# NF4 quantiser by pairs of codes, with its units and the weights' low parts placed anew, in a two-layer attention and FFN kernel

## What was changed

A unit's 16 codes are taken as 8 pairs: seven ramps and steps give the middle of the pair, and the side within the pair comes from a sign and three Prelu folds on ScalarE, which give half the distance of the pair's codes, and closing operations on VectorE. A unit has 7 + 4 operations on ScalarE and 7 + 3 on VectorE, where it had 15 and 15. The units are placed anew: 34 in the front (24 before), 12 in attention (8), 8 beside the heads (12) and 11 beside the FFN (21). In the joined stage the weights' low parts are subtracted by VectorE from PSUM and no longer by GpSimd from a second ScalarE copy; the hidden low parts go from GpSimd to VectorE too, and of the ring's low parts VectorE takes every second instead of every fourth. VectorE's steps of the joined stage run one slot later than ScalarE's, and norms, finishes, stores and loads there lag by two slots; the steps end 4 and 10 slots earlier.

```diff
-def exact_step(a, b):
-
-    d = np.float32(b - a)
-    for c in (d, np.nextafter(d, np.float32(9)), np.nextafter(d, np.float32(-9))):
-        if np.float32(a + c) == b:
-            return float(c)
-    raise AssertionError
-
-STEPS = [exact_step(a, b) for a, b in zip(CODE[:-1], CODE[1:])]
-NS4 = len(STEPS)
+def steps_between(values):
+
+    at, steps = np.float32(values[0]), []
+    for goal in values[1:]:
+        d = np.float32(goal - at)
+        near = (d, np.nextafter(d, np.float32(9)), np.nextafter(d, np.float32(-9)))
+        best = min(near, key=lambda c: abs(float(np.float32(at + c)) - float(goal)))
+        steps.append(float(best))
+        at = np.float32(at + best)
+    return steps
+
+MIDS, CUTS = BOUNDS[0::2], BOUNDS[1::2]
+STEPS = steps_between(MIDS)
+NP4 = len(STEPS)
+FOLDS = [(1.0, -0.021310321986675262, -1.037769079208374), (1.0, -0.1317858248949051, -4.437220573425293),
+         (0.21557743847370148, -0.1695622205734253 * 0.21557743847370148, -3.5628702640533447)]
+HALF = 0.02236413210630417
 SHARP = 2.0 ** 40
+TINY = 1e-30
+SIGNS = NP4 + len(FOLDS)
+NS4 = NP4 + len(FOLDS) + 2
+NA4, ND4 = NP4 + len(FOLDS) + 1, NP4 + 3
 
 
...
         self.normed = event("nf_normed")
         self.above_done = event("nf_above_done")
-        self.stepped = event("nf_stepped", 2 * NS4)
+        self.stepped = event("nf_stepped", 2 * ND4)
...
@@ -209,29 +223,55 @@
                            ALU.mult).then_inc(self.normed.sem, 1)
 
     def above_scalar(self, act, n, s, steps, width=D):
+        w = slice(0, width)
+        x, fold = self.raw[:, s, w], self.above[:, 1, w]
         for j in steps:
-            if j == 0:
-                act.wait_ge(self.normed.sem, self.normed.done(n))
-            act.wait_ge(self.stepped.sem, n * NS4 + (j - 1 + 2 * NS4))
-            act.activation(self.above[:, (s + j) % 2, 0:width], self.raw[:, s, 0:width], ACT.Relu,
-                           bias=self.sharp[:, j:j + 1], scale=SHARP).then_inc(self.above_done.sem, 1)
+            f = j - NP4 - 2
+            if j < NP4:
+                if j == 0:
+                    act.wait_ge(self.normed.sem, self.normed.done(n))
+                    act.wait_ge(self.stepped.sem, n * ND4 + ND4 + NP4)
+                elif j == 1:
+                    act.wait_ge(self.stepped.sem, n * ND4 + 2 * ND4)
+                else:
+                    act.wait_ge(self.stepped.sem, n * ND4 + 2 * ND4 + j - 1)
+                act.activation(self.above[:, j % 2, w], x, ACT.Relu,
+                               bias=self.sharp[:, j:j + 1], scale=SHARP).then_inc(self.above_done.sem, 1)
+            if f == 0:
+                act.wait_ge(self.stepped.sem, n * ND4 + 2 * ND4 + NP4 + 1)
+                act.activation(x, x, ACT.Sign, bias=self.sharp[:, SIGNS:SIGNS + 1]).then_inc(self.above_done.sem, 1)
+            if f >= 0:
+                scale, _, slope = FOLDS[f]
+                if f:
+                    act.wait_ge(self.above_done.sem, n * NA4 + NP4 + 1 + f)
+                act.activation(fold, fold if f else self.val[:, s, w], ACT.Prelu, bias=self.sharp[:, NP4 + f:NP4 + f + 1],
+                               scale=scale, alpha=slope).then_inc(self.above_done.sem, 1)
 
     def step_vector(self, dve, n, s, steps, before, width=D):
-
+        w = slice(0, width)
+        x, v, fold = self.raw[:, s, w], self.val[:, s, w], self.above[:, 1, w]
         for j in steps:
-            v = self.val[:, s, 0:width]
-            above = self.above[:, (s + j) % 2, 0:width]
-            dve.wait_ge(self.above_done.sem, n * NS4 + (j + 1))
-            if j == 0:
-                dve.wait_ge(self.stored[s], before * 16 + 16)
-                dve.tensor_scalar(v, above, STEPS[0], float(CODE[0]), ALU.min, ALU.add).then_inc(self.stepped.sem, 1)
-            else:
-
-                dve.wait_ge(self.stepped.sem, n * NS4 + (j + 2 * NS4))
-                dve.scalar_tensor_tensor(v, above, STEPS[j], v, ALU.min, ALU.add).then_inc(self.stepped.sem, 1)
+            if j < NP4:
+                above = self.above[:, j % 2, w]
+                dve.wait_ge(self.above_done.sem, n * NA4 + (j + 1))
+                if j == 0:
+                    dve.wait_ge(self.stored[s], before * 16 + 16)
+                    dve.tensor_scalar(v, above, STEPS[0], float(MIDS[0]), ALU.min, ALU.add).then_inc(self.stepped.sem, 1)
+                else:
+                    dve.wait_ge(self.stepped.sem, n * ND4 + (j + 2 * ND4))
+                    dve.scalar_tensor_tensor(v, above, STEPS[j], v, ALU.min, ALU.add).then_inc(self.stepped.sem, 1)
+            elif j == NP4:
+                dve.wait_ge(self.stepped.sem, n * ND4 + 2 * ND4 + NP4)
+                dve.tensor_tensor(x, x, v, ALU.subtract).then_inc(self.stepped.sem, 1)
+            elif j == NS4 - 1:
+                dve.wait_ge(self.above_done.sem, n * NA4 + NA4)
+                dve.scalar_tensor_tensor(fold, fold, HALF, x, ALU.add, ALU.mult).then_inc(self.stepped.sem, 1)
+                dve.wait_ge(self.stepped.sem, n * ND4 + 2 * ND4 + NP4 + 2)
+                dve.tensor_tensor(v, fold, v, ALU.add).then_inc(self.stepped.sem, 1)
 
     def finish_gpsimd(self, pool, n, s, width=D):
-        pool.wait_ge(self.stepped.sem, n * NS4 + 3 * NS4)
+        pool.wait_ge(self.stepped.sem, n * ND4 + 3 * ND4)
         v = self.blocks(self.val[:, s], width)
         pool.tensor_tensor(v, v, self.am[:, s, 0, 0:width // BLK].unsqueeze(2).broadcast_to((P, width // BLK, BLK)),
...
 
         def weight1(q):
-            if q < 5 or q >= FIRST - 12:
+            if q < 5 or q >= FIRST - 16:
                 return 0.0
             return 2.0 if q < plan.BASE[0] or q >= plan.BASE[0] + 48 else 1.6
 
         def weight2(q):
             s = plan.slots[q]
-            if q < F1 + 3 or q >= plan.tail_from - 36:
+            if q < F1 + 3 or q >= plan.tail_from - 46:
                 return 0.0
             return 1.0
 
-        spread1 = Spread(len(o_units), [weight1(q) for q in range(FIRST)])
-        spread2 = Spread(len(f_units), [weight2(q) for q in range(TOTAL)])
+        spread1 = Spread(len(o_units), [weight1(q) for q in range(FIRST)], lag=2, sync_lag=2)
+        spread2 = Spread(len(f_units), [weight2(q) for q in range(TOTAL)], lag=2, sync_lag=2)
         parts1, parts2 = ([sum(len(us[v][0]) for v in range(u % 2, u, 2)) for u in range(len(us))]
                           for us in (o_units, f_units))
 
         def of1(table, q):
-            return table[q] if q < spread1.slots else []
+            return table[q] if 0 <= q < spread1.slots else []
...
@@ -1608,9 +1647,6 @@
                     act.wait_ge(y_tiles, plan.y_base[i // 2])
                 no = plan.turn_no[i, xx]
                 act.activation(destination(i, xx)[0], pt[:, no % 2], ACT.Copy).then_inc(w_hi, 1)
-                if no:
-                    act.wait_ge(w_lo, no)
-                act.activation(whole[:], pt[:, no % 2], ACT.Copy).then_inc(w_copied, 1)
 
             def gate(i, j):
...
                 dve.tensor_tensor(hid[:, j], bank(j, 1), act_s[:, j], ALU.mult).then_inc(gone, 1)
+
+            def weight_low(i, xx):
+                hi, lo = destination(i, xx)
+                no = plan.turn_no[i, xx]
+                dve.wait_ge(w_hi, no + 1)
+                dve.tensor_tensor(lo, pt[:, no % 2], f32(hi), ALU.subtract).then_inc(w_lo, 1)
+
+            def hidden_low(i, j):
+                sl = (slice(None), i % 2, slice(j * 512, (j + 1) * 512))
+                dve.wait_ge(h_hi, plan.a_no[i, j] + 1)
+                dve.tensor_tensor(hT[:, 1][sl], hid[:, j], f32(hT[:, 0][sl]), ALU.subtract).then_inc(h_lo, 1)
 
...
@@ -1830,24 +1878,28 @@
                     nf2.max_vector(dve, 0, 0, 0)
                 for w in plan.swept(q):
                     add_heads(w)
-                if q + 2 < FIRST and (q + 2) % 4 == 3:
+                if q + 2 < FIRST and q % 2:
                     low(q + 2)
                 for i, j in plan.gates_done(q - 1, 1):
                     product(i, j)
                 for p, k in plan.sums(q - 1):
                     add(p, k)
+                for i, xx in plan.turns.get(q - 1, []):
+                    weight_low(i, xx)
+                for i, j in plan.gates_done(q - 1, 1):
+                    hidden_low(i, j)
                 for n in range(NC):
                     if q == context_slot(n) + 1:
                         round_context(n)
                 for kind, b, t, h in chain.due("dve", q):
                     link(kind, b, t, h)
-                for u, j in of1(spread1.steps, q):
+                for u, j in of1(spread1.steps, q - 1):
                     nf1.step_vector(dve, u, u % 2, [j], parts1[u])
-                    if j == 8 and u + 1 < len(o_units):
+                    if j == NP4 and u + 1 < len(o_units):
                         nf1.max_vector(dve, u + 1, (u + 1) % 2, parts1[u + 1], parts=len(o_units[u + 1][0]))
-                for u, j in of2(spread2.steps, q):
+                for u, j in of2(spread2.steps, q - 1):
```

(52 more changed lines are left out.)

## The program it belongs to

```python
def reference(x, ctx, mask, wq, wk, wv, wo, router..., scales..., w1, w2, w3):
    x = x + cross_attention(layernorm(x), ctx, mask)      # 2x512 queries, 2x1024 keys, 32 heads, 8 KV heads, rotary
    x = x + router_mix(layernorm(x))                      # softmax over 64, top 8, weighted sum of expert biases
    x = x + fake_quant(layernorm(x)) @ fake_quant(ctx)    # 8-bit codes
    x = x + ffn(layernorm(x), w1, w2, w3)                 # dq(w3) of silu(dq(w1) x) * (dq(w2) x), hidden size 2752
    return x

def nf4_quant_dequant(w):                                 # dq: all of w1, w2 (2752 x 1024), w3 (1024 x 2752)
    flat = w.reshape(-1, 64)
    absmax = jnp.max(jnp.abs(flat), axis=1, keepdims=True)
    normalized = flat / jnp.where(absmax == 0, 1.0, absmax)
    bounds = (NF4_CODE[:-1] + NF4_CODE[1:]) * 0.5         # 15 bounds between 16 uneven codes
    idx = jnp.searchsorted(bounds, normalized)
    return (NF4_CODE[idx] * absmax).reshape(w.shape)
```

## Where the time went without the edit

| what | value |
|---|---|
| time, median of three | 3427.9 us |
| profiled execution, own time | 3425.37 us |
| profiled execution, span | 3423.5 us |
| TensorE matmul busy | 3037.4 us (89%) |
| VectorE busy | 2700.3 us (79%) |
| ScalarE busy | 2296.4 us (67%) |
| GpSimd busy | 1559.7 us (46%) |
| mean granted clock of TensorE | 0.946 |
| quantiser ramps on ScalarE, joined stage | 495 operations, mean near 1146 ns |
| first quantiser step of attention, of the joined stage | at 821.2 us, at 1747.5 us |

### Its profile

One profiled execution on the slowest core, in us unless ns is written; L12 is line 12 of the kernel. 1 busy time (PEld: TensorE's weight loads), 2 busy tenths in 40 slices (PEclk: granted clock), 3 DMA queues, 4 the chain that ended last, 5 costly groups with the idle time before them and its releaser, 6 DMA issues.

```text
span 3423.5 us, 41157 instructions
## 1 busy us (share of the span) xinstructions
PE 3037.4 (89%) x14326; PEld 2465.3 (72%) x14336; DVE 2700.3 (79%) x3463; ACT 2296.4 (67%) x3083; POOL 1559.7 (46%) x904
## 2 busy tenths in 40 slices
PE   7999999989999999999966677789987877777799
PEld 6888788878888888888754555568775665566577
DVE  5899999878888888888779999984547678888842
ACT  5876777658888888888656665555446666666631
POOL 5635278872333233323266654554435443343431
PEclk9999999999999999999988898899998888899899
DMA  5454344432222222222175543342222221211111
GB/s 180 145 172 138 116 136 136 148 131 100 81 78 76 92 81 84 74 84 81 56 265 190 197 142 105 128 168 79 63 79 74 74 68 62 68 62 62 62 44 53
DMA packets 231118, 362.26 MB, mean 106 GB/s; under 512 B 19456, under 2 KB 114688, under 8 KB 230912
## 3 DMA queue, kind: packets, MB, share of 16 engines
q1 hardware_dynamic: 230912, 359.63, 31.7%
HBM read 266.90 MB, written 92.67 MB: 105 GB/s over the span
## 4 chain that ended last, share of the span: by engine, by line
DVE 20%; PE 16%; issue 7%; ACT 5%; POOL 2%; DMA 1%; DVEq 0%; SPq 0%; ACTq 0%
DVE tl_nf L231 7%; DVE tl_two L231 7%; PE tl_pa L118 4%; PE tl_pa L119 3%; PE tl_pa L120 3%; ACT tl_two L216 2%; PE tl_pt L1978 1%; DVE tl_am L196 1%; PE tl_pc L118 1%; PE tl_pc L119 1%; PE tl_pc L120 1%; ACT tl_whole L1613 1%; POOL tl_gu L1866 1%; ACT tl_nf L216 1%; DMA tl_ring<-in_L_xattn_wo 1%
## 5 line engine op out<-in xcount | busy, mean ns | idle before, releaser
L231 DVE SCALAR_TENSOR_TENSOR tl_two<-tl_two 128x1024 f32<-128x1024 f32 x294 | 450.6, 1533 | 124.5 <-ACT tl_two L216 106.5
L216 ACT ACTIVATE fr_nf_above<-fr_nf_raw,sharp 128x1024 f32<-128x1024 f32 (+1 forms) x360 | 389.5, 1098 | 117.6 <-DVE fr_nf_val L231 105.9
L216 ACT ACTIVATE tl_two<-tl_two,sharp 128x1024 f32<-128x1024 f32 x315 | 354.4, 1148 | 128.7 <-DVE tl_two L231 109.0
L231 DVE SCALAR_TENSOR_TENSOR fr_nf_val<-fr_nf_above,fr_nf_val 128x1024 f32<-128x1024 f32 (+1 forms) x336 | 402.8, 1199 | 34.8 <-ACT fr_nf_above L216 9.8
L1063 DVE CUSTOM_DVE_ANT_0 at_sc<-at_s,at_mk 128x1024 f32<-128x1024 f32 x256 | 312.3, 1220 | 116.1 <-issue 113.6
L1857 POOL TENSOR_TENSOR tl_ring_l<-tl_ring,tl_ring_h 128x1024 fp32r<-128x1024 f32 x96 | 265.3, 2769 | 199.9 <-ACT tl_ring_h L1592 199.8
L1025 ACT ACTIVATE at_pth<-at_t 128x512 fp32r<-128x512 f32 x512 | 277.3, 594 | 117.6 <-PE at_t L1125 117.2
L1078 DVE TENSOR_TENSOR at_ptl<-at_t,at_pth 128x512 fp32r<-128x512 f32 x512 | 327.3, 681 | 19.6 <-ACT at_pth L1025 19.1
L231 DVE SCALAR_TENSOR_TENSOR tl_nf<-tl_nf 128x1024 f32<-128x1024 f32 x168 | 316.3, 1883 | 22.1 <-ACT tl_nf L216 12.6
L118 PE MATMUL tl_pa<-tl_ring_h 128*128 128x512 f32 x512 | 228.1, 446 | 115.1 <-POOL tl_ring_l L1857 59.1
L1866 POOL TENSOR_TENSOR tl_gu<-tl_whole,tl_gu 128x512 fp32r<-128x512 f32 x120 | 184.4, 1536 | 295.5 <-ACT tl_whole L1613 295.5
(11 more groups left out here) (198 smaller groups left out, 8295.1 us busy)
## 6 DMA issues: line engine op xcount, KB each, us to landing
tl_raw<-dq SPq DMA_DIRECT2D x87, 512.0 KB, 3.6
tl_ring<-o_d SPq DMA_DIRECT2D x128, 256.0 KB, 3.1
tl_ring<-in_L_xattn_wo SPq DMA_DIRECT2D x128, 256.0 KB, 3.9
fr_raw<-in_L_xattn_wq SPq DMA_DIRECT2D x32, 512.0 KB, 4.5
q_d<-fr_res SPq DMA_DIRECT2D x64, 256.0 KB, 2.4
rows<-q_d SPq DMA_DIRECT2D x64, 256.0 KB, 2.6
at_inv_row<-r_d SPq DMA_DIRECT2D x64, 256.0 KB, 3.6
o_d<-at_ot SPq DMA_DIRECT2D x64, 256.0 KB, 2.0
```

The costliest lines, as they stand in the source:

```text
L216: act.activation(self.above[:, (s + j) % 2, 0:width], self.raw[:, s, 0:width], ACT.Relu, bias=self.sharp[:, j:j + 1], scale=SHARP).then_in ...
L231: dve.scalar_tensor_tensor(v, above, STEPS[j], v, ALU.min, ALU.add).then_inc(self.stepped.sem, 1)
```

## Expected

The prediction took TensorE to bound the front and attention, and VectorE the joined stage. From 3428 us it took 250 for the joined stage and added 50 for the front and 5 for attention: near 3235 us, range 3140 to 3345.

## On the chip

The kernel now needs 7.1% less time.

The changed kernel takes 3182.0 us (3182.0 to 3183.1, four runs) where the kernel before takes 3427.3 us: a ratio of 0.929, 95% interval 0.927 to 0.930. 245 us are gone; the forecast was 192, within its range. The profiled execution spans 3180.2 us.

The account below looks back on a forecast made before the run.

Parts of the forecast that it names:

- two large terms: Joined stage: 250 us less, from idle time and a higher clock; front: 50 us more.
- nine tenths of the stage: Joined stage: VectorE's busy share before the change, predicted to fall to about six tenths.
- The step on the joined stage: Joined stage: VectorE relieved, TensorE becomes the limit; two thirds of roughly 300 us idle back, some 50 from clock: 250 less.
- the forecast's count: Joined stage: 305 of 495 unit operations leave VectorE, near 470 us; low parts bring back near 195 us.
- The step on the front: Front: 34 units for 24, serial unit ends idling VectorE about 4 us each, partly hidden, and closer normalisation: 50 us longer.
- savings could not show in the front: Front: TensorE is busy 97 to 99% of the time, so nothing other engines save there can show.
- Attention: Attention: 12 units for 8 over 240 steps, gaining at most 5 us in length.
- The way to slower: Attention: 36 folds each reload tables twice at 1.3 us; front: serial stretches 8 us or more a unit; 3480 us, chance 0.06.

## Looking back

### Why the prediction was right, and where its sizes were off

**The main cause.** The kernel became 245 us faster since TensorE hardly waits for VectorE any more in the stage in which output projection and FFN are joined with the quantiser: the down products waited 130.5 us for its additions and wait 8.5 us. A unit needs 10 operations of VectorE and 11 of ScalarE for 15 and 15, and 19 units lie there for 33. TensorE's idle time in that stage fell from 332 to 80 us, and its matmuls, at a granted clock of 0.95 and 1.00 for 0.89 and 0.91, were busy 99 us less. That is 351 us; the front and attention gave 108 us back. The forecast was 3235 us, from 3140 to 3345, and 3182.0 us were measured. Its two large terms missed by 101 us to one side and 52 us to the other, so part of the total's closeness is luck.

VectorE was late there and not full. In the FFN it was busy 714 of 1095 us, and its additions stood in line behind quantiser steps that waited 106.5 us for ScalarE's ramps and took 1.53 us on average. With the low parts alone moved onto it in the kernel before, it was busy 775 us in the FFN and the FFN took 74 us less. The forecast's "nine tenths of the stage" was read from one stretch (373 of 400 us); the whole joined stage was 73% (1251 of 1705 us) and is 66%.

**The parts, by runs.** The quantiser alone, put into the kernel before, gave 193 us. In the changed kernel the old quantiser costs 162 us, and the old places of the units cost 73 us. The move alone costs 114 us in the front and 9 in attention and wins 190 us in the joined stage. The low parts on VectorE give 8 us in the changed kernel and 85 us in the kernel before; with the new quantiser at the old places, low parts and lag together cost 21 us. The lag of a slot gives nothing that the runs can show (3179.7 us without it, 3182.0 us with it). These parts do not add up: once one of them has freed VectorE, the next finds less to free.

**The step on the joined stage: right, its term too small.** Forecast was a gain of 250 us, 200 of idle time and 50 of clock; it is 351, 252 and 99. Both terms were too small. TensorE comes to within 21 us of full in the FFN, so three quarters of the idle time came back (252 of 332 us) and not two thirds of 300; and the gain by the clock was twice as large. VectorE's busy time in the stage fell by 363 us where the forecast's count gives 275 (470 less, 195 more), in part because the steps that stayed became shorter too. In time that was worth little here: with the low parts alone put back on GpSimd the changed kernel took 3190.5 us, 8 us more, so they are not what the forecast lacked. As a mechanism it was overlooked: moving the low parts also quiets GpSimd, which was busy 293 of 700 us in the FFN and is busy 48. A quantiser step there took 1533 ns on average and takes 1217. The step's own length did not change. The shortest, median and longest of the kernel before, first in the front (where the ramp lies in PSUM), then in the FFN and beside the heads (where both tensors lie in SBUF):

```profile
L231 DVE SCALAR_TENSOR_TENSOR fr_nf_val<-fr_nf_above,fr_nf_val x336: 626/1225/1228, 50.4 to 742.7; 128x1024 f32<-128x1024 f32 x161, 128x512 f32<-128x512 f32 x7
L231 DVE SCALAR_TENSOR_TENSOR tl_two<-tl_two x294: 1159/1226/2743, 2546.4 to 3284.9; 128x1024 f32<-128x1024 f32 x147
L231 DVE SCALAR_TENSOR_TENSOR tl_nf<-tl_nf x168: 1160/1226/3446, 1747.5 to 2294.0; 128x1024 f32<-128x1024 f32 x168
```

And in the FFN and beside the heads of the kernel after:

```profile
L263 DVE SCALAR_TENSOR_TENSOR tl_two<-tl_two x66: 1212/1216/1227, 2541.3 to 3002.2; 128x1024 f32<-128x1024 f32 x66
L263 DVE SCALAR_TENSOR_TENSOR tl_nf<-tl_nf x48: 1209/1219/3333, 1861.7 to 2237.1; 128x1024 f32<-128x1024 f32 x48
```

The median is about 1.22 us in all five. What has gone is the FFN's tail, 2743 ns at worst before and 1227 after; beside the heads, where GpSimd is still busy 242 of 484 us, it stays (3333 ns). In the front, with GpSimd busy 466 of 764 us, no step was longer than 1228 ns, so GpSimd's load alone does not do it. With the low parts taken off GpSimd in the kernel before the mean in the FFN fell to 1298 ns, and with them put back in the changed kernel it rose from 1217 to 1395 ns. The Trainium skill (SBUF — State Buffer, Terms) says of the port pair that VectorE and GpSimd share: "Lock-allocated, exclusive, held for the full instruction". The trace agrees: of the 294 steps in the FFN of the kernel before, 77 took over 1.4 us, and each of these overlapped a GpSimd instruction; of the 116 that overlapped none, the longest took 1228 ns. In the front 243 steps over 1024 columns overlapped one and none took over 1228 ns. That it is the ramp's place in PSUM that spares the front was not tested by a run.

**The step on the front: right in sign, half its size.** Forecast were 50 us more, it is 102 us: 74 us of TensorE's idle time and 27 of longer matmuls, at a granted clock of 0.95 for 0.98. VectorE's work is as good as equal, 657 us in 764 us before and 664 us in 866 us after, so the amount of work is not what lengthened it. Three things form one cycle per unit: the ramps and steps by turns, the stretch of subtraction, sign and folds in which VectorE waits for ScalarE, and the normalisation, whose maxima still come after step 8, so that 3 steps of the unit are left before the next unit needs it, where there were 6. The forecast named the last two, at about 4 us of VectorE's idle time a unit (136 us for 34), and let the greater part be hidden. VectorE waited 109 us at the two places, 64 for the first ramp and 45 for the folds, and little of it was hidden. Taking out either place alone gives little: maxima and normalisation three steps earlier gave 5 us of front, most of two folds left out gave 13 us, and each time VectorE waited longer at the other place. Both together gave 49 us. VectorE's lateness seems to reach TensorE over GpSimd, which rotates tiles, normalises units and makes the weights' low parts in one order: GpSimd waited 101.6 us for VectorE's maxima (73.1 before) and TensorE 52.5 us for the low parts (5.5 before, 17.8 with both places eased). The link between these waits is read from the program's order and not tested. What makes up the other half of the 102 us was not separated.

**The front has a knee, which the forecast did not see.** With 24, 26, 28, 30 and 34 new units it takes 752, 755, 759, 777 and 866 us: under 2 us a unit up to 28, 9 us each to 30, 22 us each from there to 34. The forecast also held that savings could not show in the front; with the quantiser alone put into the kernel before, it took 755 us for 764. The price of one more unit could not be read as an average.

**Attention: right to within 1 us.** Forecast at most 5 us, measured 5.8 us with 12 units. With 16 it grows by 13 us more.

**The way to slower did not come.** It was that each fold in attention reloads ScalarE's tables twice. Sign and Prelu needed no other activation tables. The table loads after are those of Silu in the FFN and of Sqrt and Exp in the chain, in number as before (7, 5 and 4), with three single ones elsewhere, as before; none stands at a sign or a fold:

```profile
L1656 ACT ACT_TABLE_LOAD x7 | 9.0, 1283 | 0.1
...
L1670 ACT ACT_TABLE_LOAD x5 | 6.4, 1283 | 0.1
...
L1683 ACT ACT_TABLE_LOAD x4 | 5.1, 1283 | 0.1
```

### What to carry to other kernels

Before work is moved to a stage that looks balanced, time that stage at three loads: its cost may be near nothing up to a knee and large behind it, here under 2 us a unit and then 22. The move of four units back brought 80 us more, and a spread of 28 units in the front, 16 in attention, 6 beside the heads and 15 beside the FFN, with the lag taken out, 112 us. When an engine holds up a stage, ask whether it is full or late, and look at the longest instances of its operations and not only at the mean: work moved onto it can pay if it takes the load off the engine that held it up. It paid 85 us in the kernel before, 8 us in the changed one, and together with the lag it lost 21 us with the cheaper quantiser at the old places. If two waits stand in one cycle, taking out one shows next to nothing; take out both before calling either harmless.

### What the runs showed of the hardware that was not expected

- A scalar_tensor_tensor of 128x1024 with both tensors in SBUF takes 1226 ns in the median but up to 2743 ns in the FFN and 3446 ns beside the heads of the kernel before, and every one over 1.4 us overlapped a GpSimd instruction; with one input in PSUM it took at most 1228 ns, with GpSimd busy 61% of the time.
- Taking low parts off GpSimd and a second copy off ScalarE made the kernel before 85 us faster, though VectorE, its busiest engine beside TensorE, got 195 us more to do by the count (64 us more of busy time). How much of the 85 us comes from shorter steps, from ScalarE's 180 copies and from the shorter chain of a turn was not separated.
- Sign and Prelu on ScalarE alternated with Relu, Exp and Copy with no table load between them; a fold of 128x1024 took 1.14 to 1.16 us in attention, as a ramp did (1.15 us).
